# Layer-2 experts on one core: a slot's weights split into two parts, each handed over by its own semaphore

## The chip, the cores and the metric

The kernel runs on one core of a Trainium2 chip. The metric is the device time of one execution in microseconds (us), lower is better. The engines that matter here are TensorE (PE, matrix products), VectorE (DVE), ScalarE (ACT), GpSimd (POOL) and SyncE (SP, which issues most of the transfers).

## The reference, cut to what matters

The program is a stack of four layers of attention and feed-forward on 2048 tokens of 256 values. The change is in the feed-forward of layer 2, a mixture of experts: one shared expert for all tokens, and seven routed experts of which each token goes to two.

```python
def _L2_ffn_ref(x, sg, su, sd, rg, ru, rd, wr, rb):
    H, I, E_ROUTED, TOP_K = (256, 704, 7, 2)
    def _expert(h, g, u, d):
        return jnp.einsum('...i,hi->...h', jax.nn.silu(h @ g.T) * (h @ u.T), d)
    shared_out = _expert(x, sg, su, sd)
    logits = x @ wr.T + rb
    probs = jax.nn.softmax(logits, axis=-1)
    scores, idx = jax.lax.top_k(probs, TOP_K)
    scores = scores / scores.sum(axis=-1, keepdims=True)
    w = jnp.sum(scores[..., None] * jax.nn.one_hot(idx, E_ROUTED, dtype=x.dtype), axis=-2)
    out = shared_out
    for e in range(E_ROUTED):
        out = out + w[..., e:e + 1] * _expert(x, rg[e], ru[e], rd[e])
    return out
```

An expert thus has an input side (g and u, 256 to 2 x 704) and an output side (d, 704 to 256).

## The kernel before

The whole network is one program of stages with a barrier of all engines between them; the changed function `experts` (tag `f`, `gated=True`) is the stage of layer 2, from 1615 to about 2072 us of the profiled execution. Nothing else in the program calls it.

**Tiles.** Tokens are worked on in tiles of 128. The stage handles 54 tiles in a fixed order, numbered n: tiles 0 to 6 are the shared expert's on the first 7 token tiles (`OWN`), tiles 7 to 44 are routed tiles (`TILES` = 38; the tokens sorted by expert and padded to whole tiles), and tiles 45 to 53 (`LAST`) are the shared expert's again, on the other 9 token tiles. How many routed tiles an expert gets is known only at run time: VectorE makes a table `ends` (7 plus the number of routed tiles up to and with expert e) and a table `tile_e` (the expert of each routed tile). The kernel's inputs give the experts 0 to 6 in turn 9, 8, 5, 2, 5, 3 and 6 tiles; the first six of these counts can be read from the times at which GpSimd was released.

**Weights.** An expert's weights come in one transfer of 128 x 4352 values into one buffer, `w_stage`. Each is then split into a high and a low part (a rounded copy, and the difference to it), since a product is made of three matmuls: high x high, high x low, low x high. `w_split` has two slots (`SLOTS` = 2), used in turn. Columns 0 to 2815 (`WIN`) are the input side, 2816 to 4351 (1536 columns) the output side. The weights are made ready nine times, split(0) to split(8): split(0) is the shared expert, split(e + 1) routed expert e, split(8) the shared expert again. Three engines take part:

- SyncE (`load_weights`, L1829 to L1833) issues load s into `w_stage` when split(s - 1) is done (`w_ready`).
- GpSimd (`split`, L1858 to L1869) waits for load s, then for the slot, then copies (L1867, CAST) and subtracts (L1869, TENSOR_TENSOR). The slot is free when the last tile of the expert two before has been through its output product: `down_ps`, which TensorE raises once for each tile, has reached `ends` of that expert.
- TensorE (`project_in`, L2199) waits, ahead of the input products of a tile, for the `w_ready` of its expert (L2206).

**TensorE's order.** One loop, written out by hand, one turn for each n:

```python
for n in range(-3, ALL):
    if routed(n + 3):
        turn_x(n + 3)
    if 0 <= n + 2 < ALL and not (gated and n + 2 == 0):
        project_in(n + 2)
    if 0 <= n + 1 < ALL:
        turn_h(n + 1)
    if n >= 0:
        project_out(n)
```

`turn_x` is two transposes (L2184), `project_in` three parts of six matmuls (L140 to L142), each part raising `in_ps`, `turn_h` six transposes (L2231), `project_out` seventeen matmuls (L2241 to L2247), the last of which raises `down_ps`. The input products of a tile thus run two turns ahead of its output products. TensorE works through its instructions strictly in this order, so a wait at one of them holds all behind it. VectorE, ScalarE and the tiles' transfers (4 buffers each way) follow the same order of n.

**The stage's two ends.** At its start, GpSimd issues 32 scattering transfers that sort the tokens by expert (L1879) between split(0) and split(1), and the first routed tile waits for them. At its end, GpSimd issues 32 gathering transfers (L1889) as soon as the last routed tile's result has been stored, while TensorE works on tiles 45 to 53; VectorE adds the gathered rows to the result.

Of the kernel before, what the change touches and what calls it, by code (L numbers as in the profile page):

```python
# [5 lines left out]
F32 = mybir.dt.float32  # L6
F32R = mybir.dt.float32r
BF16 = mybir.dt.bfloat16
I32 = mybir.dt.int32
# [1736 lines left out]
def experts(nc, sh, d, tag, layer, width, gated):  # L1746

    with ExitStack() as ctx:
        def sb(name, shape, dt=F32):
            return ctx.enter_context(nc.sbuf_tensor(f"{tag}_{name}", shape, dt))  # L1750
# [18 lines left out]
        if not gated:  # L1769
# [13 lines left out]
        first, second, chosen = sb("first", [P, NT, NE]), sb("second", [P, NT, NE]), sb("chosen", [P, NT, NE])  # L1783
        totals, pos = sb("totals", [P, P]), sb("pos", [P, NT, NE])
        n_tiles, before, ends, ends_f = sb("n_tiles", [P, NE]), sb("before", [P, NE, NE]), sb("ends", [P, NE], I32), sb("ends_f", [P, NE])
        starts, picked = sb("starts", [P, NE]), sb("picked", [P, 2, NT, NE])
        passed, tile_e_f, tile_e = sb("passed", [P, TILES, NR - 1]), sb("tile_e_f", [P, TILES]), sb("tile_e", [P, TILES], I32)
        dest_f, dest = sb("dest_f", [P, 2, NT]), sb("dest", [P, 2, NT], I32)
# [5 lines left out]
        y_second = spare.rearrange("p (t d) -> p t d", d=D)  # L1794
        (s_loaded, stats, stats_ready, rstd_ready, xn_ready, ms_ready, rms_ready, t_ready, xnT_ps, xnT_high, xnT_kept, logits_ps,
         iota_ready, tri_ready, step, top_ready, exp_ready, chosen_ready, totals_ps, totals_ready, rank_ps, table_ready, route_ready,
         wts_ready, wtsT_ps, wtsT_ready, bias_ps, bias_read, b1_ps, b1_ready, w_loaded, w_taken, w_high, w_ready, wr_high, wr_ready,
         turned_ps, xT_high, xT_ready, in_ps, act_ready, h_ready, hT_ps, hT_high, hT_ready, down_ps, y_ready, summed,
         *slots) = semaphores(
            nc, ctx, tag, "s_loaded stats stats_ready rstd_ready xn_ready ms_ready rms_ready t_ready xnT_ps xnT_high xnT_kept "  # L1800
            "logits_ps iota_ready tri_ready step top_ready exp_ready chosen_ready totals_ps totals_ready rank_ps table_ready "
            "route_ready wts_ready wtsT_ps wtsT_ready bias_ps bias_read b1_ps b1_ready w_loaded w_taken w_high w_ready wr_high wr_ready "
            "turned_ps xT_high xT_ready in_ps act_ready h_ready hT_ps hT_high hT_ready down_ps y_ready summed "
            + " ".join([f"xs_loaded{i}" for i in range(XB)] + [f"y_stored{i}" for i in range(YB)]))
        xs_loaded, y_stored = slots[:XB], slots[XB:]
# [41 lines left out]
        @block.gpsimd  # L1847
        def _(pool):
            pool.iota(iota_i[:], [[1, TILES]], base=0, channel_multiplier=0).then_inc(iota_ready, 1)
            pool.affine_select(out=tri[:], in_=sh.ones[:], compare_op=ALU.is_gt, fill=0.0, base=0,  # L1850
                               pattern=[[1, P]], channel_multiplier=-1).then_inc(tri_ready, 1)
            for g in range(NT // GROUP):
                layernorm_pool(pool, sh, stats_ready, rstd_ready, g, n=GROUP)
                if not gated:
                    pool.wait_ge(ms_ready, g + 1)
                    pool.tensor_tensor(rms[:], ms[:], sh.minus_half[:], ALU.pow).then_inc(rms_ready, 1)

            def split(s):  # L1858
                pool.wait_ge(w_loaded, 16 * s + 16)
                if gated and s == SLOTS:  # L1860
                    pool.wait_ge(down_ps, OWN)
                elif s >= SLOTS:
                    e = s - SLOTS - (1 if gated else 0)
                    pool.wait_ge(down_ps, pool.value_load(ends[0:1, e:e + 1], min_val=OWN + 1, max_val=OWN + TILES))
                pool.sem_inc(w_taken, 1)
                k = s % SLOTS
                pool.tensor_copy(w_split[:, k, 0], w_stage[:]).then_inc(w_high, 1)  # L1867
                pool.wait_ge(w_high, s + 1)
                pool.tensor_tensor(w_split[:, k, 1], w_stage[:], w_split[:, k, 0].bitcast(F32), ALU.subtract).then_inc(w_ready, 1)  # L1869

            pool.wait_ge(xn_ready, NT // GROUP)
            split(0)
            if not gated:
                split(1)
            pool.wait_ge(sh.zeroed, 16)
            pool.wait_ge(route_ready, 1)
            for t in range(NT):
                for k in range(2):
                    pool.indirect_dma_start(out=sh.x_sorted[:, :], out_offset=bass.IndirectOffsetOnAxis(ap=dest[:, k, t:t + 1], axis=0),  # L1879
                                            in_=xn[:, t], in_offset=None).then_inc(scattered, 16)  # L1880
            pool.wait_ge(table_ready, 1)
            for s in range(1 if gated else 2, SEQ):
                split(s)
            pool.wait_ge(w_ready, SEQ)
            for i in range(YB):
                pool.wait_ge(y_stored[i], 16 * len(range(i, TILES, YB)))
            for t in range(NT):
                for k, into in enumerate((xn, y_second)):
                    pool.indirect_dma_start(out=into[:, t], out_offset=None, in_=sh.y_sorted[0:TILES * P, :],  # L1889
                                            in_offset=bass.IndirectOffsetOnAxis(ap=dest[:, k, t:t + 1], axis=0))\  # L1890
                        .then_inc(gathered[t // (NT // GQ)], 16)

        @block.vector
        def _(dve):
# [82 lines left out]
            def route():  # L1977
                dve.wait_ge(rank_ps, 1)
                rank = route_p[:, P:2 * P].rearrange("p (t e) -> p t e", e=NE)
                count = route_p[:, 2 * P:2 * P + NE]  # L1980
                link(dve.tensor_scalar(n_tiles[:], count, 1.0 / P, (P / 2 - 0.5) / P, ALU.mult, ALU.add))
                link(dve.tensor_scalar(n_tiles[:], n_tiles[:], ROUND, None, ALU.add))
                link(dve.tensor_scalar(n_tiles[:], n_tiles[:], ROUND, 1.0, ALU.subtract, ALU.max))
                link(dve.tensor_tensor(before[:], upto[:], n_tiles[:].unsqueeze(1).to_broadcast([P, NE, NE]), ALU.mult))
                link(dve.tensor_reduce(ends_f[:], before[:], AX.X, ALU.add))
                link(dve.tensor_tensor(starts[:], ends_f[:], n_tiles[:], ALU.subtract))
                link(dve.scalar_tensor_tensor(pos[:], starts[:].unsqueeze(1).to_broadcast([P, NT, NE]), float(P), rank, ALU.mult, ALU.add))
                dve.tensor_tensor(picked[:, 0], first[:], pos[:], ALU.mult)
                link(dve.tensor_tensor(picked[:, 1], second[:], pos[:], ALU.mult))
                link(dve.tensor_reduce(dest_f[:], picked[:], AX.X, ALU.add))  # L1990
                dve.tensor_copy(dest[:], dest_f[:]).then_inc(route_ready, 1)
                dve.tensor_scalar(ends[:], ends_f[:], float(OWN), None, ALU.add)
                link(dve.tensor_tensor(passed[:], iota_t[:].unsqueeze(2).to_broadcast([P, TILES, NR - 1]),
                                       ends_f[:, 0:NR - 1].unsqueeze(1).to_broadcast([P, TILES, NR - 1]), ALU.is_ge))
                link(dve.tensor_reduce(tile_e_f[:], passed[:], AX.X, ALU.add))
                dve.tensor_copy(tile_e[:], tile_e_f[:]).then_inc(table_ready, 1)
# [178 lines left out]
        def _(pe):  # L2175
# [8 lines left out]
                    ins = pe.transpose(turned_p[:, c * P:(c + 1) * P], xs[:, r % XB, c * P:(c + 1) * P], sh.ident[:])  # L2184
                ins.then_inc(turned_ps, 1)

            slot = {}

            def w_in(n, k, hl, part):
                at = k * PER  # L2190
# [8 lines left out]
            def project_in(n):  # L2199
                if routed(n):  # L2200
                    r = n - OWN
                    e = pe.value_load(tile_e[0:1, r:r + 1], min_val=0, max_val=NR - 1)
                    s = e + (1 if gated else 0)
                    slot[n] = s % SLOTS
                    pe.wait_ge(w_ready, s + 1)
                    pe.wait_ge(xT_ready, r + 1)  # L2206
                    x = [[xT[:, r % 2, hl, c * P:(c + 1) * P] for hl in range(2)] for c in range(KD)]
                else:
                    if n in (0, OWN + TILES):
                        pe.wait_ge(w_ready, 1 if n == 0 else SEQ)  # L2210
                    t = own_tile(n)
                    x = [[xnT[:, hl, c, t * P:(t + 1) * P] for hl in range(2)] for c in range(KD)]
                for part in range(N_IN):
                    if gated:
                        if n and part != 1:
                            pe.wait_ge(h_ready, 2 * (n - 1) + part // 2 + 1)
                        out = bank[part][:, 0:512 if part < 2 else PER - 1024]
                    else:
                        if n >= 2:
                            pe.wait_ge(act_ready, n - 1)  # L2220
                        out = bank[n % 2][:]
                    product_split(pe, out, x, [[w_in(n, c, hl, part) for hl in range(2)] for c in range(KD)]).then_inc(in_ps, 1)
# [10 lines left out]

            def project_out(n):
                pe.wait_ge(hT_ready, HT_PARTS * (n + 1))
                if n >= 2:
                    pe.wait_ge(y_ready, n - 1)
                out = y_p[n % 2][:, 0:D]
# [937 lines left out]
```

## Time and profile before

| | us |
|---|---|
| median of 3 runs | 2456.48 |
| lowest and highest run | 2456.41 and 2458.32 |
| the profiled execution | 2459.02 |
| its span, first to last instruction | 2457.3 |
| TensorE busy in the span | 2039.8 (83%) |
| VectorE busy | 1511.4 (62%) |
| ScalarE busy | 1114.1 (45%) |
| GpSimd busy | 907.4 (37%) |
| mean granted clock of TensorE, share of full speed | 0.910 |

All times of the trace count from the start of the span. The profiled execution is 2.54 us above the median, so a sum made against it is carried to the median by taking off those 2.54 us. "Granted clock" is the share of full speed (2.4 GHz) that the chip gave TensorE: 1.00 is 2.4 GHz, 0.50 is 1.2 GHz, and a figure between is a mean over a stretch with both. In a row of the timeline the first number is the start and the second the duration, and the bracket at its end is how long the engine had been idle before and what released it. Matmuls overlap, so their cost is read from start to start. A unit "q" behind an engine's name (SPq, PEldq) is its instruction queue.

### The profile page before, as it was taken

The numbers are of one execution on the slowest core, as the hardware profiler recorded it, in microseconds if no ns is written. First come the engines' busy times: TensorE is split into PE (matmuls) and PEld (weight loads), VectorE is DVE, ScalarE is ACT, GpSimd is POOL, SyncE is SP. The second block draws the span as 40 slices with busy tenths as digits, with TensorE's granted clock in tenths as the row PEclk, the third lists the DMA queues.
The fourth block names the chain that finished last, engine by engine and source line by source line (L and its number), as shares of the span: only waits on it lengthen the run. The fifth ranks groups of instructions, "written<-read, shape, count | busy, mean of one in ns | idle before, by whom it ended". The sixth has DMA issues, their size and how long they took to land. (4 is left out here: it accounts for less than half of the span.)

```text
span 2457.3 us, 37428 instructions
## 1 busy us (share of the span) xinstructions
PE 2039.8 (83%) x12676; PEld 1720.3 (70%) x12676; DVE 1511.4 (62%) x3480; ACT 1114.1 (45%) x2445; POOL 907.4 (37%) x696
## 2 busy tenths in 40 slices
PE   3898963548999989999969997967997897885895
PEld 3887851336777777777749786756997897775684
DVE  4889857846888877777647014573443445554565
ACT  2777743435767767777620542312332232221342
POOL 3656632334544545454410000027224435120762
PEclk8999986768999999999989999968998998887898
DMA  5000010020000000000027001012222303310223
GB/s 178 14 14 14 10 46 0 0 79 9 5 10 5 5 27 5 10 5 5 1 76 239 0 0 52 9 73 88 99 76 101 108 28 113 128 44 35 84 96 144
DMA packets 52567, 125.21 MB, mean 51 GB/s; under 512 B 13028, under 2 KB 28525, under 8 KB 49078
## 3 DMA queue, kind: packets, MB, share of 16 engines
q1 hardware_dynamic: 35222, 95.02, 11.2%
q0 software_dynamic: 6816, 18.62, 2.4%
q10 hardware_dynamic: 10368, 9.44, 1.2%
q8 instruction: 99, 1.62, 0.3%
q14 instruction: 62, 0.51, 0.1%
HBM read 99.59 MB, written 23.48 MB: 50 GB/s over the span
## 5 line engine op out<-in xcount | busy, mean ns | idle before, releaser
L940 POOL TENSOR_TENSOR c_probs<-c_probs,c_rsums 128x1024 f32<-128x1024 f32 x128 | 242.3, 1894 | 259.6 <-DVE c_rsums L1026 259.6
L116 POOL TENSOR_TENSOR rstd<-var,minus_half 128x2 f32<-128x2 f32 (+2 forms) x44 | 37.9, 862 | 558.1 <-DVE var L104 558.1
L1030 DVE TENSOR_TENSOR c_probsT<-bank,c_probsT 128x1024 fp32r<-128x1024 f32 x128 | 156.2, 1220 | 138.0 <-ACT c_probsT L1146 137.8
L1141 ACT ACTIVATE c_probs<-bank,c_negmax 128x512 f32<-128x512 f32 x256 | 174.5, 685 | 44.9 <-DVE c_negmax L1022 44.2
L1146 ACT ACTIVATE c_probsT<-bank 128x1024 fp32r<-128x1024 f32 x128 | 131.3, 1026 | 83.0 <-PE bank L1280 83.0
L294 POOL TENSOR_TENSOR a_probs<-a_probs,a_rsums 128x1024 f32<-128x1024 f32 x64 | 121.7, 1902 | 100.9 <-DVE a_rsums L365 100.9
L1022 DVE TENSOR_REDUCE c_negmax<-bank 128x2 f32<-128x1024 f32 x128 | 156.1, 1220 | 3.1 <-PE bank L1271 1.1
L1280 PE MATMUL bank<-ident,c_probs 128*128 128x128 f32 x1024 | 136.9, 278 | 15.5 <-POOL c_probs L940 8.2
L1295 PE MATMUL bank<-c_probsT,c_v 128*128 128x256 f32 x1024 | 140.9, 291 | 9.7 <-DVE c_probsT L1030 3.9
L1295 PEld LDWEIGHTS bank<-c_probsT,c_v 128*128 128x128 f32 x1024 | 128.9, 193 | 20.3 <-issue 11.9
L1280 PEld LDWEIGHTS bank<-ident,c_probs 128*128 128x128 f32 x1024 | 114.6, 143 | 33.0 <-issue 20.7
L452 ACT ACTIVATE a_probs<-a_sm,a_negmax 128x256 f32<-128x256 f32 x256 | 126.4, 497 | 0.0
L1271 PE MATMUL bank<-c_k,c_q 64*128 64x512 f32 x768 | 124.7, 430 | 1.5 <-DVE c_k L989 1.5
L2025 DVE TENSOR_TENSOR f_h<-bank,f_act_out 128x512 f32<-128x512 f32 x54 | 37.4, 692 | 135.3 <-PE bank L142 135.2
L140 PE MATMUL bank<-f_w_split,f_xT 128*128 x228 | 90.8, 398 | 20.9 <-POOL f_w_split L1869 20.9
L542 PE MATMUL bank<-ident,a_probs 128*128 128x128 f32 x512 | 73.2, 290 | 36.0 <-POOL a_probs L294 30.6
L1867 POOL CAST f_w_split<-f_w_stage 128x4352 fp32r<-128x4352 f32 x9 | 34.4, 3822 | 179.1 <-PE bank L2243 175.3
L369 DVE TENSOR_TENSOR a_probsT<-bank,a_probsT 128x1024 fp32r<-128x1024 f32 x64 | 78.1, 1220 | 35.7 <-ACT a_probsT L459 35.6
L2241 PE MATMUL bank<-f_w_split,f_hT 128*128 (+1 forms) x324 | 96.9, 299 | 2.2 <-DVE f_hT L2047 2.2
L459 ACT ACTIVATE a_probsT<-bank 128x1024 fp32r<-128x1024 f32 x64 | 65.7, 1026 | 70.5 <-PE bank L542 69.5
L357 DVE CUSTOM_DVE_ANT_0 a_sm<-bank,a_lowered 128x256 f32<-128x256 f32 x256 | 92.7, 418 | 3.9 <-PE bank L528 3.9
L542 PEld LDWEIGHTS bank<-ident,a_probs 128*128 128x128 f32 x512 | 61.1, 149 | 42.8 <-POOL a_probs L294 38.4
(490 smaller groups left out, 6115.0 us busy)
## 6 DMA issues: line engine op xcount, KB each, us to landing
f_w_stage<-in_L_w SPq DMA_DIRECT2D x9, 2176.0 KB, 7.8
d_pieces<-in_L_tw SPq DMA_DIRECT2D x32, 512.0 KB, 4.5
h_w_stage<-in_L_w SPq DMA_DIRECT2D x8, 1024.0 KB, 6.9
x_sorted<-zero SPq DMA_DIRECT2D x1, 4864.0 KB, 20.0
y_sorted<-f_y ACTq DMA_DIRECT2D x38, 128.0 KB, 1.7
f_xs<-x_sorted ACTq DMA_DIRECT2D x34, 128.0 KB, 2.0
c_w_stage<-in_L_w SPq DMA_DIRECT2D x8, 512.0 KB, 4.1
c_ctxT<-in_ctxT SPq DMA_DIRECT2D x16, 256.0 KB, 2.7
```

The source lines that it names most:

```text
L294: pool.tensor_tensor(both, both, rsums[:, U % 4].rearrange("p a t -> p (a t)").unsqueeze(2).to_broadcast([P, 2 * TPB, S]), ALU.mult).then_ ...
L452: act.activation(probs[:, U % NB, a, t], sm[:, U % 3, a, t], ACT.Exp, bias=negmax[:, U % 4, a, t:t + 1], accum_out=sums[:, U % 4, a, t:t + ...
L542: ins = pe.transpose(turned_p[:, a, at:at + P], probs[:, U % NB, a, t, c * P:(c + 1) * P], sh.ident[:])
L940: pool.tensor_tensor(probs[:, U % NB], probs[:, U % NB], rsums[:, U % 4].unsqueeze(2).to_broadcast([P, 2, SK]), ALU.mult)\
L1022: dve.tensor_reduce(negmax[:, U % 4], s_p[U % 2], AX.X, ALU.max, negate=True).then_inc(max_ready, 1)
L1030: dve.tensor_tensor(probsT[:, :, 1, U % TPB], turned_p, probsT[:, :, 0, U % TPB].bitcast(F32), ALU.subtract)\
L1141: act.activation(probs[:, U % NB, par], s_p[U % 2][:, par], ACT.Exp, bias=negmax[:, U % 4, par:par + 1], accum_out=sums[:, U % 4, par:par ...
L1146: act.activation(probsT[:, :, 0, U % TPB], turned_p, ACT.Copy).then_inc(probsT_high, 1)
L1271: ins = pe.matmul(s_p[U % 2][:, par], q[rows, a, m, t * P:(t + 1) * P], k[rows, b, m], start=(n == 0), stop=(n == 2))
L1280: ins = pe.transpose(turned_p[:, par, c * P:(c + 1) * P], probs[:, U % NB, par, c * P:(c + 1) * P], sh.ident[:])
L1295: ins = pe.matmul(values_p[:, par * S:(par + 1) * S], v[:, i % 2, kt, 2 * m + par], probsT[:, par, hl, :, kt * P:(kt + 1) * P], start=(kt ...
L2241: pe.matmul(out, high, w_out(n, c, 0), start=(c == 0), stop=False)
```

## The change

Each split is made in two parts. The input side (columns 0 to 2815) is copied and subtracted first and raises a new semaphore, `w_in_ready`; the output side (1536 columns) follows and raises `w_ready`. For the input side GpSimd now waits only until the slot's last user has had its input products (`in_ps`, three for each tile, against a new table `in_ends`), and for the output side until it has had its output products (`down_ps`, as before). TensorE waits for `w_in_ready` ahead of a routed tile's input products, and, new, for `w_ready` ahead of each routed tile's output products. The loads are issued as before, after `w_ready`.

```diff
+        in_ends = sb("in_ends", [P, NE], I32)
...
             def split(s):
                 pool.wait_ge(w_loaded, 16 * s + 16)
-                if gated and s == SLOTS:
+                k, e = s % SLOTS, s - SLOTS - 1
+                if s == SLOTS:
+                    pool.wait_ge(in_ps, N_IN * OWN)
+                elif s > SLOTS:
+                    pool.wait_ge(in_ps, pool.value_load(in_ends[0:1, e:e + 1], min_val=N_IN * (OWN + 1), max_val=N_IN * (OWN + TILES)))
+                pool.sem_inc(w_taken, 1)
+                pool.tensor_copy(w_split[:, k, 0, 0:WIN], w_stage[:, 0:WIN]).then_inc(w_high, 1)
+                pool.wait_ge(w_high, 2 * s + 1)
+                pool.tensor_tensor(w_split[:, k, 1, 0:WIN], w_stage[:, 0:WIN], w_split[:, k, 0, 0:WIN].bitcast(F32), ALU.subtract)\
+                    .then_inc(w_in_ready, 1)
+                if s == SLOTS:
                     pool.wait_ge(down_ps, OWN)
-                elif s >= SLOTS:
-                    e = s - SLOTS - (1 if gated else 0)
+                elif s > SLOTS:
                     pool.wait_ge(down_ps, pool.value_load(ends[0:1, e:e + 1], min_val=OWN + 1, max_val=OWN + TILES))
                 pool.sem_inc(w_taken, 1)
-                k = s % SLOTS
-                pool.tensor_copy(w_split[:, k, 0], w_stage[:]).then_inc(w_high, 1)
-                pool.wait_ge(w_high, s + 1)
-                pool.tensor_tensor(w_split[:, k, 1], w_stage[:], w_split[:, k, 0].bitcast(F32), ALU.subtract).then_inc(w_ready, 1)
+                pool.tensor_copy(w_split[:, k, 0, WIN:WCOLS], w_stage[:, WIN:WCOLS]).then_inc(w_high, 1)
+                pool.wait_ge(w_high, 2 * s + 2)
+                pool.tensor_tensor(w_split[:, k, 1, WIN:WCOLS], w_stage[:, WIN:WCOLS], w_split[:, k, 0, WIN:WCOLS].bitcast(F32),
+                                   ALU.subtract).then_inc(w_ready, 1)
...
                 dve.tensor_scalar(ends[:], ends_f[:], float(OWN), None, ALU.add)
+                dve.tensor_scalar(in_ends[:], ends_f[:], float(N_IN), float(N_IN * OWN), ALU.mult, ALU.add)
...
             def project_in(n):
-                    e = pe.value_load(tile_e[0:1, r:r + 1], min_val=0, max_val=NR - 1)
+                    e = expert[n] = pe.value_load(tile_e[0:1, r:r + 1], min_val=0, max_val=NR - 1)
...
-                    pe.wait_ge(w_ready, s + 1)
+                    pe.wait_ge(w_in_ready, s + 1)
...
-                        pe.wait_ge(w_ready, 1 if n == 0 else SEQ)
+                        pe.wait_ge(w_in_ready, 1 if n == 0 else SEQ)
...
             def project_out(n):
                 pe.wait_ge(hT_ready, HT_PARTS * (n + 1))
+                if routed(n):
+                    pe.wait_ge(w_ready, expert[n] + 2)
+                elif n in (0, OWN + TILES):
+                    pe.wait_ge(w_ready, 1 if n == 0 else SEQ)
```

GpSimd's queue at split(2) and split(3), the first that wait for a slot. The names in the brackets are those that earlier stages gave to the same semaphores; before, `a_probsT_ready` stands for `w_loaded`, `e1_s_ps` for `down_ps` and `a_att_ready` for `w_high`. Before:

```order
L1867 CAST f_w_split<-f_w_stage 128x4352 [waits a_probsT_ready,e1_s_ps]
L1869 TENSOR_TENSOR f_w_split<-f_w_stage,f_w_split 128x4352 [waits a_att_ready]
L1864 TENSOR_LOAD f_ends [waits a_probsT_ready]
L1864 ISA x2
L1867 CAST f_w_split<-f_w_stage 128x4352 [waits e1_s_ps]
L1869 TENSOR_TENSOR f_w_split<-f_w_stage,f_w_split 128x4352 [waits a_att_ready]
```

The same place in the changed kernel, where `e1_v_ready` stands for `in_ps` and `e1_max_ready` for `down_ps`:

```order
L1867 CAST f_w_split<-f_w_stage 128x2816 [waits a_probsT_ready,e1_v_ready]
L1869 TENSOR_TENSOR f_w_split<-f_w_stage,f_w_split 128x2816 [waits a_att_ready]
L1876 CAST f_w_split<-f_w_stage 128x1536 [waits e1_max_ready]
L1878 TENSOR_TENSOR f_w_split<-f_w_stage,f_w_split 128x1536 [waits a_att_ready]
L1865 TENSOR_LOAD f_in_ends [waits a_probsT_ready]
L1865 ISA x2
L1867 CAST f_w_split<-f_w_stage 128x2816 [waits e1_v_ready]
L1869 TENSOR_TENSOR f_w_split<-f_w_stage,f_w_split 128x2816 [waits a_att_ready]
L1874 TENSOR_LOAD f_ends
L1874 ISA x2
L1876 CAST f_w_split<-f_w_stage 128x1536 [waits e1_max_ready]
L1878 TENSOR_TENSOR f_w_split<-f_w_stage,f_w_split 128x1536 [waits a_att_ready]
```

Two instructions for each split have become four, the wait for `down_ps` has moved from the first of them to the third, and a second table is read.

TensorE's queue where a routed tile's input products end and another's output products begin. Before:

```order
L142 MATMUL bank<-f_w_split,f_xT 128x384
L2231 MATMUL bank<-ident,f_h 128x128 [waits e1_gate_ready,e1_q_ready]
L2231 MATMUL bank<-ident,f_h 128x128 x5
L2241 ISA [waits e1_max_ready,e1_gate_ready]
L2241 MATMUL bank<-f_w_split,f_hT 128x256
```

In the changed kernel (`a_x_done` stands for `w_ready`):

```order
L142 MATMUL bank<-f_w_split,f_xT 128x384
L2242 MATMUL bank<-ident,f_h 128x128 [waits e1_s_ps,e1_gate_exp]
L2242 MATMUL bank<-ident,f_h 128x128 x5
L2256 ISA [waits e1_exp_ready,a_x_done,e1_s_ps]
L2256 MATMUL bank<-f_w_split,f_hT 128x256
```

No matmul has moved; the first instruction of `project_out` waits for three semaphores where it waited for two.

## Rows read from the trace of the kernel before

**Rows 1.** Waits from 1560 to 2040 us: us in total, times, longest.

```profile
POOL f_w_split L1867 <- PE bank L2243: 175.3, 7, 47.5
...
PE bank L140 <- POOL f_w_split L1869: 20.9, 3, 13.4
```

**Rows 2.** Timeline of TensorE: start, duration, what, idle before and releaser.

```profile
1716.66 0.38 PE L2184 MATMUL bank<-ident,f_xs 128*128 128x128 f32 x2
1717.88 0.49 PE L140 MATMUL bank<-f_w_split,f_xT 128*128 x1 [0.84 <-POOL f_w_split L1869]
...
1744.84 0.38 PE L2184 MATMUL bank<-ident,f_xs 128*128 128x128 f32 x2
1744.98 0.48 PE L140 MATMUL bank<-f_w_split,f_xT 128*128 x1
...
1748.92 0.82 PE L2231 MATMUL bank<-ident,f_h 128*128 128x128 f32 x6
...
1880.31 0.38 PE L2184 MATMUL bank<-ident,f_xs 128*128 128x128 f32 x2
1894.07 0.79 PE L140 MATMUL bank<-f_w_split,f_xT 128*128 x1 [13.38 <-POOL f_w_split L1869]
...
1900.81 0.82 PE L2231 MATMUL bank<-ident,f_h 128*128 128x128 f32 x6
...
1903.50 0.38 PE L2184 MATMUL bank<-ident,f_xs 128*128 128x128 f32 x2
...
1950.92 0.38 PE L2184 MATMUL bank<-ident,f_xs 128*128 128x128 f32 x2
...
1966.28 0.38 PE L2184 MATMUL bank<-ident,f_xs 128*128 128x128 f32 x2
```

**Rows 3.** Timeline of GpSimd, the splits 1 and 5.

```profile
1704.22 3.82 POOL L1867 CAST f_w_split<-f_w_stage 128x4352 fp32r<-128x4352 f32 x1
...
1880.65 3.81 POOL L1867 CAST f_w_split<-f_w_stage 128x4352 fp32r<-128x4352 f32 x1 [20.38 <-PE bank L2243]
1884.54 9.34 POOL L1869 TENSOR_TENSOR f_w_split<-f_w_stage,f_w_split 128x4352 fp32r<-128x4352 f32 x1
```

**Rows 4.** Windows: us, busy by engine, granted clock, DMA share, GB/s.

```profile
1731.00:1880.30 149.30, 149.30 (x950) 136.54 (x950) 70.78 (x177) 50.44 (x110) 40.21 (x6) 1.00 0.24 84
...
1894.00:1903.50 9.50, 9.43 (x41) 8.30 (x42) 2.37 (x6) 1.91 (x4) 0.00 (x0) 0.67 0.65 248
```

**Rows 5.** Groups of GpSimd by form: busy us, mean ns, idle before.

```profile
L1869 POOL TENSOR_TENSOR f_w_split<-f_w_stage,f_w_split 128x4352 fp32r<-128x4352 f32 x9 | 85.5, 9505 | 0.7
...
L2356 POOL TENSOR_TENSOR h_w_split<-h_w_stage,h_w_split 128x2048 fp32r<-128x2048 f32 x8 | 36.4, 4549 | 0.6
L1867 POOL CAST f_w_split<-f_w_stage 128x4352 fp32r<-128x4352 f32 x9 | 34.4, 3822 | 179.1 <-PE bank L2243 175.3 <-DVE f_xn L110 3.8
...
L2354 POOL CAST h_w_split<-h_w_stage 128x2048 fp32r<-128x2048 f32 x8 | 15.1, 1892 | 14.9 <-DMA h_w_stage<-in_L_w 14.9
```

**Rows 6.** DMA issues of the page: count, KB each, us to landing.

```profile
f_w_stage<-in_L_w SPq DMA_DIRECT2D x9, 2176.0 KB, 7.8
```

**Rows 7.** TensorE's queue on lines 2202 and 2243: ns minimum, median, maximum.

```profile
L2202 PEldq TENSOR_LOAD <-f_tile_e x38: 297/299/497, 1714.8 to 1991.3; - x38
...
L2243 PEldq FUSED_REGOPS  x10: 46/46/46, 1871.3 to 1948.7; - x10
```

**Rows 8.** Timelines of GpSimd and VectorE at the start of the stage.

```profile
1636.96 9.39 POOL L1869 TENSOR_TENSOR f_w_split<-f_w_stage,f_w_split 128x4352 fp32r<-128x4352 f32 x1
...
1637.87 8.52 DVE L1938 CAST f_iota_t<-f_iota_i 128x38 f32<-128x38 int32 x1
...
1652.00 0.29 DVE L1954 TENSOR_TENSOR f_logits<-bank,f_small 128x128 f32<-128x128 f32 x1 [4.58 <-PE bank L131]
```

**Rows 9.** Timeline, TensorE at the first routed tile's transposes.

```profile
1707.67 0.69 PE L2184 MATMUL bank<-ident,f_xs 128*128 128x128 f32 x2 [10.27 <-DMA f_xs<-x_sorted]
```

**Rows 10.** Timeline of GpSimd at the first gathering transfer.

```profile
2020.19 1.02 POOL L1889 DMA_INDIRECT f_xn<-y_sorted,f_dest  x1 [33.31 <-DMA y_sorted<-f_y]
```

More of the change, by code:

```diff
@@ L1796, in experts @@
          iota_ready, tri_ready, step, top_ready, exp_ready, chosen_ready, totals_ps, totals_ready, rank_ps, table_ready, route_ready,
-         wts_ready, wtsT_ps, wtsT_ready, bias_ps, bias_read, b1_ps, b1_ready, w_loaded, w_taken, w_high, w_ready, wr_high, wr_ready,
+         wts_ready, wtsT_ps, wtsT_ready, bias_ps, bias_read, b1_ps, b1_ready, w_loaded, w_taken, w_high, w_in_ready, w_ready, wr_high, wr_ready,
          turned_ps, xT_high, xT_ready, in_ps, act_ready, h_ready, hT_ps, hT_high, hT_ready, down_ps, y_ready, summed,
@@ L1801, in experts @@
             "logits_ps iota_ready tri_ready step top_ready exp_ready chosen_ready totals_ps totals_ready rank_ps table_ready "
-            "route_ready wts_ready wtsT_ps wtsT_ready bias_ps bias_read b1_ps b1_ready w_loaded w_taken w_high w_ready wr_high wr_ready "
+            "route_ready wts_ready wtsT_ps wtsT_ready bias_ps bias_read b1_ps b1_ready w_loaded w_taken w_high w_in_ready w_ready wr_high wr_ready "
             "turned_ps xT_high xT_ready in_ps act_ready h_ready hT_ps hT_high hT_ready down_ps y_ready summed "
@@ L2185, in turn_x @@
                 ins.then_inc(turned_ps, 1)
-            slot = {}
+            slot, expert = {}, {}
             def w_in(n, k, hl, part):
```

## The prediction

> **What bounds the kernel now.** I read the waits first, over the expert stage of layer 2 alone, since the change touches nothing else. TensorE waits for GpSimd's split of the weights three times, 20.9 us together, 13.4 at the longest [rows 1]; GpSimd in its turn is released seven times by a tile's last output product [rows 1]. That is a ring: slot free, split, products. Then I read TensorE's timeline turn by turn. From 1731 to 1880 us TensorE is busy 149.30 of 149.30 us at a granted clock of 1.00 [rows 4]: there TensorE alone sets the pace. Its turns start at 1744.84 and, 20 turns later, at 1880.31 [rows 2], so a routed turn takes 135.47 / 20 = 6.77 us. Whatever a turn takes above that is a stall, and as the turns follow each other strictly, each stall is on the path.
>
> Which turns? A turn starts with its two transposes (0.14 us: 1744.84 to 1744.98) and the input products of the tile two ahead.
> - Turn 5 (tile 7, the first routed one) should start its products at 1716.66 + 0.14 = 1716.80 and does at 1717.88, released by the split [rows 2]: 1.08 us.
> - Turn 29 (tile 31, the first of expert 4) lasts from 1880.31 to 1903.50 [rows 2], 23.19, so 16.42 us too long. Expert 3 has two tiles only, just TensorE's lead: expert 2's last output products end with turn 28, only then GpSimd starts (1880.65 [rows 3]), and TensorE's very next work needs the result. It waits 13.38 us and then runs cold: its input products take 1900.81 - 1894.07 = 6.74 us where they took 1748.92 - 1744.98 = 3.94 in a warm turn [rows 2], with a granted clock of 0.67 over that stretch [rows 4], a mixture of 1.2 and 2.4 GHz. So 2.80 of the 16.42 us is clock.
> - Turn 37 (tile 39, the first of expert 6) lasts from 1950.92 to 1966.28 [rows 2], 15.36, so 8.59 us too long. Expert 5 has three tiles, so split 7 could start at the end of turn 35, one full turn (6.77 us) before its result was needed.
>
> Together 1.08 + 16.42 + 8.59 = 26.09 us. All this is the same mechanism: a split of 13.4 us (1880.65 to 1884.54 + 9.34 = 1893.88 [rows 3]) has to fit between the last output product of one expert and the first input product of the expert two later, and a short expert between them leaves no room.
>
> **The change part by part.**
>
> *The two parts' lengths.* A copy takes 3.822 us for 4352 columns and 1.892 for 2048, a subtraction 9.505 and 4.549 [rows 5], so 0.838 and 2.151 ns a column with a small fixed cost. Between a copy and its subtraction lie 1884.54 - 1880.65 - 3.81 = 0.08 us [rows 3]. The input part: 1.892 + 768 x 0.838 / 1000 = 2.54, then 0.08, then 4.549 + 768 x 2.151 / 1000 = 6.20, together 8.8 us. The output part: 1.46 + 0.08 + 3.45 = 5.0 us. With the seam, a whole split is 13.9 instead of 13.4: 0.5 us more of GpSimd, which is idle for 175.3 us in front of these splits [rows 1]. That idle time covers it, so I cost it at nothing.
>
> *When each part can start.* I follow the ring in the new time, in which turn 29 starts at T = 1880.31 - 1.08 = 1879.23 and each later turn 6.77 after the last. An input part needs its load landed (7.8 us after the issue [rows 6], which follows the split before), and the input products of the slot's last tile, which end 0.14 + 3.94 = 4.08 us into the turn two before its output products.
> - Split 1: starts at 1704.22 [rows 3], behind the scatter, unchanged. Input part ready at 1713.0, needed at 1716.8: 3.8 us to spare, stall gone.
> - Split 4's output part starts when turn 23 ends, T - 5 x 6.77 = 1845.4 (expert 2 has the five tiles behind it), and ends at 1850.4; load 5 has landed at 1858.2.
> - Split 5 (expert 4): slot's last input products in turn 26, T - 3 x 6.77 + 4.08 = 1863.0. Input part 1863.2 to 1872.0; needed at T + 0.14 = 1879.4. **7.4 us to spare** where 13.38 were missing. Output part from 1879.4 to 1884.4, needed in turn 31 by `project_out`, at T + 13.5 + 4.6 = 1897.4: 13 to spare.
> - Split 6 (expert 5): load lands at 1892.2, input part to 1901.0, needed in turn 34 at T + 33.9 = 1913.1; output part done at 1906.4.
> - Split 7 (expert 6): load lands at 1914.2, input part to 1923.0, needed in turn 37 at T + 54.2 + 0.1 = 1933.5: 10.5 to spare. Here the load, not the slot, comes last. Output part from the end of turn 35 (T + 47.4 = 1926.6) to 1931.6, needed some 20 us later.
> - Split 8: done by about 1954, needed at about 1974. The splits 2 and 3 serve experts behind 9 and 8 tiles and have tens of us.
>
> So all three stalls go, with TensorE's own turns next in line, and the term is the whole **-26.1 us**: 1.08, 16.42, 8.59.
>
> *The new wait on TensorE.* Ahead of 38 routed `project_out` stands one wait more, against expert + 2. Queued behind it are the seventeen output products and every later turn. It is satisfied long before in each case above. What is left is the cost of the instruction. The queue already reads a table entry for each of the 38 tiles, 299 ns each [rows 7], and TensorE still has no gap in 149.30 us [rows 4]: the queue runs ahead of the array. Lower bound 0. Upper bound, if it were wholly exposed, one register operation of 46 ns [rows 7] for each: 38 x 0.046 = 1.7 us. I take 0, because the larger table read is hidden at the same rate, and keep 1.7 for the range.
>
> *The other additions.* GpSimd reads a second table entry for each split from the third on: taken like TensorE's, 0.3 us, 0.5 at most [rows 7], against spare times of 7 us and more. VectorE gets one small operation for `in_ends`, under 0.3 us (one of 128x128 took 0.29 [rows 8]), after the sorted positions have been handed over. It delays own tiles before 1697 at most; TensorE then waits 10.27 us for the scattered rows anyway [rows 9], which covers it. Were that cover gone it would cost its 0.3.
>
> *The start of the stage.* Split 0 in four pieces meets VectorE. The rows show a tiny conversion of 38 columns that took 8.52 us, from 1637.87 to 1646.39, while GpSimd's subtraction ran from 1636.96 to 1646.35 [rows 8]. The masks that depend on it take about 1 us more; the logits come at 1652.00 [rows 8]. The Trainium skill says of this (SBUF — State Buffer, section SBUF: two separate sides) that VectorE and GpSimd share a pair of ports as an exclusive lock, held for the whole instruction; this trace agrees, with the conversion ending 0.04 us after the subtraction. By that rule four shorter instructions let VectorE in earlier, or make it queue four times; the second is a rival below.
>
> *What happens to the gain later.* The stage ends with TensorE on tiles 45 to 53 and, beside it, the gathering transfers, which begin at 2020.19 when the last routed result has been stored [rows 10]. Both hang on turn 44, so both move by 26.1. Behind lies a barrier; the last stage moves as one.
>
> **Sum.** 2459.02 - 26.1 = 2432.9 for an execution like the profiled one; that one lay 2.54 above the median, so 2430.4.
>
> **The rivals.**
>
> *Part of the stalls stays (about 2446).* If the input part could not start before the output products after all, for example because the load or GpSimd's own order held it back, only its shorter length would count: 13.4 - 8.8 = 4.6 us at each of the two long stalls, plus the 1.08. That is 10.3 us, 2446.2. It decides when split 5's input part starts later than 1870.6, which is 7.4 us later than I work out, and even a load that took 7.8 + 4.8 = 12.6 us [rows 6] would delay nothing yet, since load 5 lands 4.8 before the slot is free. Little speaks for it.
>
> *The gain is swallowed at the stage's end (about 2455).* If the gather hung on something that doesn't move, the barrier would stay. Against: GpSimd waited 33.31 us for the store of the last routed tile before it [rows 10].
>
> *Slower: the clock falls under unbroken work (2460 and far above).* The turns from 1717 to about 2040 would now be one run without a gap, over 320 us, where the longest so far is some 160. If the chip took the clock to 1.2 GHz in it, a turn would cost up to 6.77 us more; four such turns (26.1 / 6.77 = 3.9) eat the gain, six give 2430.4 + 40.6 = 2471. What speaks for it: no stretch that long is in the trace. Against: 149.30 us at 1.00 with no gap [rows 4]; the clock was low only after idle time. The Trainium skill (TensorE: Matmul & The Clock Gate, section What's actually happening) has it the same way, activity releasing the throttle; no run here shows it for 320 us.
>
> *Slower by routing: VectorE queues behind each of split 0's four pieces.* The pieces start 3.9 us before the old subtraction, at 1633.1, and end by 1647.0, so the masks are made by about 1648, before the logits at 1652.00 [rows 8]. Only beyond that, and beyond the 10.27 us of [rows 9], would it cost anything. I give it no time of its own.
>
> **How the numbers follow.** All stalls gone: 0.91. Part stays: 0.04. Swallowed: 0.02. Slower: 0.03. The likeliest gives 2430.4. Around it: up to 1.7 for the new wait; 1.9 us between the three runs of before; and up to 2.8 either way for what a cold start costs, since later stages have waits too and 2.80 is what one took here. Upwards 1.7 + 1.9 + 2.0, downwards 1.9 + 2.0: 2426.5 to 2436. The rivals' 0.09 stay outside. 0.2% of this kernel, 4.9 us, is about what a measurement can tell from no change. The first two cases are faster by more (0.95), the third within (0.02), the fourth slower (0.03).
>
> **What would show it.** In the profile after: no wait of TensorE for either subtraction of `w_split`; the routed turns at 6.77 us through turns 29 and 37; granted clock 1.00 from 1731 to 1990; split 5's first copy released by an input product near 1863; copies of 2.5 and 1.5 us, subtractions of 6.2 and 3.4; the first gathering transfer near 1994. Wrong would be: a wait at `project_out` for the output part, a turn above 6.82 us throughout (the new wait is exposed), a stall left at turn 29, or an end of the stage that moved by less than its turns.

## The result: 2424.72 us, and the profile after

| | before | after |
|---|---|---|
| median, us | 2456.44 (4 runs, 2451.29 to 2458.32) | 2424.72 (4 runs, 2424.10 to 2425.26) |
| profiled execution, us | 2459.02 | 2424.84 |
| its span, us | 2457.3 | 2423.1 |

The ratio is 0.9873, with a 95% interval of 0.9857 to 0.9890: the changed kernel is faster, by 31.7 us between the medians where 26.0 were forecast. The measured time lies 1.8 us below the range (2426.5 to 2436.0).

The waits in the expert stage, from 1690 to 1990 us of the changed kernel (who waits for whom: us in total, times, longest):

```profile
POOL f_w_split L1867 <- PE bank L142: 88.3, 4, 34.4
...
POOL f_w_split L1867 <- DMA f_w_stage<-in_L_w: 26.2, 3, 9.7
POOL f_w_split L1876 <- PE bank L2258: 21.4, 3, 7.1
...
PE bank L2195 <- DMA f_xs<-x_sorted: 9.0, 1, 9.0
```

Against [rows 1]: TensorE's wait for a split (20.9 us) has no row any more. GpSimd's first copy is now released by an input product (L142) or by the load, and its second copy (L1876) by an output product. The wait for the scattered rows is TensorE's only one left in this stretch.

The timeline of TensorE at turn 29, where it had waited 13.38 us [rows 2]; L2195 is the line of `turn_x`, L2242 that of `turn_h`:

```profile
1873.79 0.38 PE L2195 MATMUL bank<-ident,f_xs 128*128 128x128 f32 x2
1873.93 0.48 PE L140 MATMUL bank<-f_w_split,f_xT 128*128 x1
...
1877.82 0.82 PE L2242 MATMUL bank<-ident,f_h 128*128 128x128 f32 x6
1880.48 0.38 PE L2195 MATMUL bank<-ident,f_xs 128*128 128x128 f32 x2
```

No bracket, so no idle time: turn 29 is a turn like any other. But it takes 1880.48 - 1873.79 = 6.69 us, not 6.77, and its input products 1877.82 - 1873.93 = 3.89, not 3.94 [rows 2]. That difference runs through all routed turns.

GpSimd at the splits 5, 6 and 7:

```profile
1858.09 2.54 POOL L1867 CAST f_w_split<-f_w_stage 128x2816 fp32r<-128x2816 f32 x1 [12.36 <-PE bank L142]
1860.71 6.29 POOL L1869 TENSOR_TENSOR f_w_split<-f_w_stage,f_w_split 128x2816 fp32r<-128x2816 f32 x1
1874.12 1.47 POOL L1876 CAST f_w_split<-f_w_stage 128x1536 fp32r<-128x1536 f32 x1 [7.12 <-PE bank L2258]
1875.67 3.50 POOL L1878 TENSOR_TENSOR f_w_split<-f_w_stage,f_w_split 128x1536 fp32r<-128x1536 f32 x1
1888.85 2.54 POOL L1867 CAST f_w_split<-f_w_stage 128x2816 fp32r<-128x2816 f32 x1 [9.67 <-DMA f_w_stage<-in_L_w]
...
1911.91 2.54 POOL L1867 CAST f_w_split<-f_w_stage 128x2816 fp32r<-128x2816 f32 x1 [9.14 <-PE bank L142]
```

The input part of split 5 is done at 1867.0 and needed at 1873.93: 6.9 us to spare. Split 6 waits for its load. For split 7 the row names an input product; its load was issued at 1902.80 and took 8.4 us in that stretch, while the slot's last input products (tile 35, turn 33) had ended near 1904.7, so it was the load, as worked out.

The windows of the changed kernel (us, busy of PE, PEld, DVE, ACT, POOL, granted clock, DMA share, GB/s):

```profile
1704.50:1713.30 8.80, 8.79 (x43) 7.76 (x44) 2.79 (x7) 2.29 (x5) 8.72 (x3) 0.75 0.15 43
1713.00:1990.00 277.00, 277.00 (x1776) 253.91 (x1775) 130.90 (x327) 93.20 (x202) 100.21 (x31) 1.00 0.26 92
```

277 us of TensorE without a gap, at a granted clock of 1.00, the full 2.4 GHz.

Where did the 34.2 us between the two spans go? The stage's first load and the next stage's first load, in the kernel before:

```profile
1615.78 0.34 SPq L1836 DMA_DIRECT2D f_wr<-in_L_wr  x1
...
2072.24 0.33 SPq L2528 DMA_DIRECT2D g_wl<-in_L_wl  x1
```

The same in the changed kernel, with TensorE's first routed transposes between them:

```profile
1613.94 0.34 SPq L1837 DMA_DIRECT2D f_wr<-in_L_wr  x1
...
1704.51 0.48 PE L2195 MATMUL bank<-ident,f_xs 128*128 128x128 f32 x1 [9.01 <-DMA f_xs<-x_sorted]
...
2039.45 0.33 SPq L2543 DMA_DIRECT2D g_wl<-in_L_wl  x1
```

Ahead of the stage 1.84 us, behind it (2457.3 - 2072.24) - (2423.1 - 2039.45) = 1.41, in code that the change doesn't touch. In the stage 456.46 - 425.51 = 30.95. Of these, 1.32 lie ahead of the first routed transposes (1707.67 [rows 9], now 1704.51) and **29.63** behind, where 26.1 were forecast.

### The profile page after: what moved, and what is told of

Read it like the earlier page. It is cut to its first block and busy times, and to the rows that moved or that the text cites. A ratio compares the mean times of both kernels' runs of the same rounds, so it can differ in the third digit from the quotient of the medians.

```text
span 2423.1 us, 37468 instructions
## 1 busy us (share of the span) xinstructions
PE 2021.9 (83%) x12669; PEld 1705.4 (70%) x12676; DVE 1510.8 (62%) x3481; ACT 1115.2 (46%) x2445; POOL 912.1 (38%) x714
## 3 DMA queue, kind: packets, MB, share of 16 engines
q8 instruction: 99, 1.62, 0.3%
## 5 line engine op out<-in xcount | busy, mean ns | idle before, releaser
L140 PE MATMUL bank<-f_w_split,f_xT 128*128 x228 | 88.5, 388 | 0.0
L141 PE MATMUL bank<-f_w_split,f_xT 128*128 x228 | 85.4, 374 | 0.0
```

## The experiments

The total of one run moves by several us for reasons outside the stage: 23 later executions of the kernel before spread from 2449.09 to 2463.36. So beside each median I read from each trace the **routed stretch**: from the first routed transposes to the next stage's first load. It was 364.57 us before and 334.94 after. I also read the time of the input products of a routed tile, of an own tile, and of the output products (start to start, the median over turns at full clock).

**Is the difference a trait of the program or of one execution?** Both kernels were run again, unchanged.

> The kernel before, unchanged, traced a second time. In the first trace its routed turns of TensorE took 6.77 us and the attention of layer 0 took 3.4 us longer up to 160 us than in the trace of the changed kernel. Theory A (both are traits of one execution or one chip): routed turns near 6.69 here, and layer 0 as in the trace after. Theory B (both are traits of the program): 6.77 again, time ratio 1.000 with the kernel before.

Measured: ratio 1.0005 (0.9993 to 1.0016), median 2455.46; routed turn 6.77 again, routed stretch 363.70. Its span is 4.6 us shorter than in the first trace, 3.1 of them gone before the expert stage begins. So the turn's length belongs to the program (theory B), and the drift in other stages to the execution (theory A).

> The changed kernel, unchanged, beside runs of the kernel before on the same chip. Theory A (the stalls are worth 26.1 us and the other 5.6 came from elsewhere, not from the change): 26 us faster than the runs of before taken beside it, ratio 0.9894. Theory B (the change itself is worth 31.7): ratio 0.987.

Measured: 2423.54 against 2455.64, ratio 0.9864 (0.9848 to 0.9880); turn 6.69, routed stretch 335.08. Theory A's ratio, 0.9894, lies outside the interval, and theory B's, 0.987, inside it: the change is worth more than the stalls.

**What makes a routed turn 0.08 us shorter?** No matmul was changed. What did move is memory: the new table `in_ends` takes 32 bytes in each partition and was allotted ahead of `xs`, `xT`, `h`, `hT` and others. The kernel before got an unused tile there:

```diff
         n_tiles, before, ends, ends_f = sb("n_tiles", [P, NE]), ...
+        unused = sb("unused", [P, NE], I32)
```

> The kernel before, with one unused tile of 32 bytes a partition at the place of in_ends, so that all tiles behind it (xs, xT, h, hT, y) lie where they lie in the changed kernel. Theory C (the faster routed turn comes from where the operands lie): turns of 6.69 us, three stalls kept, about 3.3 us faster than before, 2453. Theory A or B of the other runs: 6.77 as before, no difference.

Measured: ratio 0.9979 (0.9967 to 0.9990), median 2451.12; turn 6.69, routed stretch 361.38, the three stalls still there. Its timeline of TensorE at a turn in the middle (L2185 `turn_x`):

```profile
1772.15 0.38 PE L2185 MATMUL bank<-ident,f_xs 128*128 128x128 f32 x2
1776.18 0.82 PE L2232 MATMUL bank<-ident,f_h 128*128 128x128 f32 x6
1778.84 0.38 PE L2185 MATMUL bank<-ident,f_xs 128*128 128x128 f32 x2
```

1778.84 - 1772.15 = 6.69. A tile that nothing reads makes the kernel before faster. Now the opposite, the changed kernel without the shift:

```diff
-        in_ends = sb("in_ends", [P, NE], I32)
...
         y = sb("y", [P, YB, D])
+        in_ends = sb("in_ends", [P, NE], I32)
```

> The changed kernel with in_ends allotted behind all other tiles of the stage, so that these lie as in the kernel before. Theory C: routed turns back at 6.77 us, about 3.3 us slower than the changed kernel. If placement doesn't matter: the same time as the changed kernel.

Measured: median 2430.05, ratio 0.9892 (0.9876 to 0.9909) to before; turn 6.77, no stall, routed stretch 338.30. Its timeline:

```profile
1774.25 0.38 PE L2195 MATMUL bank<-ident,f_xs 128*128 128x128 f32 x2
1778.33 0.82 PE L2242 MATMUL bank<-ident,f_h 128*128 128x128 f32 x6
1781.03 0.38 PE L2195 MATMUL bank<-ident,f_xs 128*128 128x128 f32 x2
```

1781.03 - 1774.25 = 6.78. The four kernels make a square, routed stretch in us (one trace where one figure stands; differences are between means):

| | tiles where they were | tiles 32 bytes on | difference |
|---|---|---|---|
| one-piece splits | 364.57 and 363.70 | 361.38 | -2.8 |
| two-piece splits | 338.30 | 334.94 and 335.08 | -3.3 |
| difference | -25.8 | -26.4 | |

The hand-over in two parts is worth 25.8 to 26.4 us wherever the tiles lie, and the 32 bytes 2.8 to 3.3 us in either kernel. Both are shown. The medians of the whole program (2455.64 and 2451.12; 2430.05 and 2423.54) give 25.6 and 27.6 us for the hand-over, and 4.5 and 6.5 for the 32 bytes; the surplus over the stretch is no larger than the drift of the other stages, and is not assigned.

**Whose place is it?** Three more placements of unused bytes in the kernel before, and one in the changed kernel.

> The kernel before with an unused tile of 64 bytes a partition at the place of in_ends, where 32 bytes took the routed turn from 6.77 to 6.69 us. If the speed goes by the operands' start modulo 64 bytes: 6.77 again, input products 3.94, output products 2.12. If any move helps, or a larger period counts: something else, 6.69 for instance.

> The kernel before with the unused 32 bytes behind xs and xT and ahead of act_out, h, hT and y. If TensorE's own operands count, the input products (from xT) stay at 3.94 us and the output products (from hT) go to 2.09. If what the other engines read and write beside it counts, the input products change too, to 3.89.

> The kernel before with the unused 32 bytes ahead of hT and y alone; xs, xT, act_out and h stay. If the output products' speed goes by hT's own place (TensorE reads its stationary operand there): output products 2.09 us, routed input products 3.94, own input products 3.81. If it goes by where the neighbours' operands lie (act_out, h, written by ScalarE and VectorE meanwhile): 2.12 as before, and own input products unchanged too.

> The changed kernel with 32 more unused bytes a partition ahead of act_out, h, hT and y: xs and xT lie 32 bytes behind their place in the kernel before, the others 64 bytes. If each operand's own place counts, the best of what was seen adds up: routed input products 3.89 us (as with xT at +32), output products 2.07 and own input products 3.79 (as with the others at +64); a routed turn of 6.67 instead of 6.69, about 1.2 us over the stage, too little to tell in the total. If the places count only together, the input products go back to 3.94.

The three in the kernel before were executed once each (2452.04, 2449.94 and 2447.55 us), which says nothing of the total. Measured in the traces, with those above:

| kernel | `xT` moved by, bytes | `hT` moved by, bytes | routed input, us | own input, us | output, us | routed turn, us |
|---|---|---|---|---|---|---|
| before, before_again, after_last | 0 | 0 | 3.94 | 3.81 | 2.12 | 6.77 |
| before_pad, after, after_again | 32 | 32 | 3.89 | 3.84 | 2.09 | 6.69 |
| before_pad64 | 64 | 64 | 3.94 | 3.79 | 2.07 | 6.72 |
| before_pad_h | 0 | 32 | 3.93 | 3.84 | 2.09 | 6.73 |
| before_pad_hT | 0 | 32, `h` 0 | 3.94 | 3.79 | 2.09 | 6.73 or 6.75 |
| after_pad | 32 | 64 | 3.89 | 3.79 | 2.09 | 6.69 |

The routed input products go with `xT`, TensorE's stationary operand in them: 3.94 at 0 and 64 (3.93 in one), 3.89 at 32. The output products go with `hT`: 2.12 at 0, 2.09 at 32. But the two kernels at 64 differ (2.07 and 2.09), and the own input products change though their operands, `xnT` and `w_split`, lie ahead of every inserted tile and never moved. `before_pad64` thus met its forecast in the input products (3.94) and missed it in the output products and the turn, and `before_pad_hT` missed it in the own input products (3.79, not 3.81). So an operand's own place is not all of it; where other tiles lie counts too. Which tiles, and with what period, stays open: no operand was moved alone, and the nearest to it is `hT` together with `y`.

The traces tell a little more of where the time lies (start to start, medians). Behind the first of the seventeen output products, the starts lie 116 to 125 ns apart in the kernel before, in a pattern that repeats every six matmuls, and 117 or 118 ns apart throughout in the changed kernel: the difference runs through the group and is not one wait. Of the eighteen own input products only the first ten differ between placements (by up to 11 ns), and the last eight agree within 3 ns. The hoped-for sum in `after_pad` came for two of the three figures; its time, 2428.01 (ratio 0.9871, 0.9850 to 0.9892), tells nothing from the changed kernel's.

**Which half of the change pays?** Both halves have the tiles where the changed kernel has them. First the slot freed in two parts, handed over whole:

```diff
-                    pe.wait_ge(w_in_ready, s + 1)
+                    pe.wait_ge(w_ready, s + 1)
...
-                if routed(n):
-                    pe.wait_ge(w_ready, expert[n] + 2)
-                elif n in (0, OWN + TILES):
-                    pe.wait_ge(w_ready, 1 if n == 0 else SEQ)
```

> One half of the change alone: the slot is freed in two parts (GpSimd splits the input part early), but TensorE waits for the whole split (w_ready) ahead of the input products, and not again ahead of the output products. By the ring worked out in the prediction: turn 5 waits for the end of split 1, 1.6 us; turn 29 waits for split 5's output part, which can only start at the end of turn 28: 5.1 us, and up to 2.8 for the cold clock; turn 37 nothing, since 5.1 is under one turn. So 6.7 to 9.5 us slower than the changed kernel, 2431 to 2434. If the wait that counts were the hand-over and not the slot: nearly all three stalls back, 2450.

Its timeline at the turns 5 and 29:

```profile
1713.64 0.52 PE L140 MATMUL bank<-f_w_split,f_xT 128*128 x1 [1.65 <-POOL f_w_split L1878]
...
1874.03 0.38 PE L2195 MATMUL bank<-ident,f_xs 128*128 128x128 f32 x2
1879.52 0.79 PE L140 MATMUL bank<-f_w_split,f_xT 128*128 x1 [5.11 <-POOL f_w_split L1878]
1885.62 0.82 PE L2242 MATMUL bank<-ident,f_h 128*128 128x128 f32 x6
1888.28 0.38 PE L2195 MATMUL bank<-ident,f_xs 128*128 128x128 f32 x2
```

1.65, 5.11 and nothing at turn 37, as worked out. Turn 29 took 14.25 us, 7.56 too many; its input products ran 6.10 us instead of 3.89, so 2.21 of that is clock. The routed stretch is 344.09, 9.1 us above the changed kernel, inside the 6.7 to 9.5 expected. The median, 2438.48 (ratio 0.9939, 0.9919 to 0.9960), is not: it lies 13.8 us above the changed kernel's, outside the 2431 to 2434 expected. The rest lies outside the stretch, and I can't assign it: behind the stage this trace spends 387.9 us, and the two traces of the changed kernel 383.7 and 387.1.

Then the slot freed whole, handed over in two:

```diff
-                if s == SLOTS:
-                    pool.wait_ge(in_ps, N_IN * OWN)
-                elif s > SLOTS:
-                    pool.wait_ge(in_ps, pool.value_load(in_ends[0:1, e:e + 1], ...
+                if s == SLOTS:
+                    pool.wait_ge(down_ps, OWN)
+                elif s > SLOTS:
+                    pool.wait_ge(down_ps, pool.value_load(ends[0:1, e:e + 1], ...
...
-                if s == SLOTS:
-                    pool.wait_ge(down_ps, OWN)
-                elif s > SLOTS:
-                    pool.wait_ge(down_ps, pool.value_load(ends[0:1, e:e + 1], ...
```

> The other half alone: the split waits for the whole slot (down_ps, as before), but hands over the input part first. By the ring: turn 5 free; turn 29 waits 8.9 us and up to 2.8 for the clock; turn 37 waits 8.9 - 6.8 = 2.1 and perhaps some clock. So 11 to 15 us slower than the changed kernel, 2436 to 2440. If only the hand-over mattered: the time of the changed kernel, 2424.

Its timeline at the turns 29 and 37 (L2191 `turn_x`):

```profile
1872.53 0.38 PE L2191 MATMUL bank<-ident,f_xs 128*128 128x128 f32 x2
1881.78 0.79 PE L140 MATMUL bank<-f_w_split,f_xT 128*128 x1 [8.87 <-POOL f_w_split L1869]
...
1889.76 0.38 PE L2191 MATMUL bank<-ident,f_xs 128*128 128x128 f32 x2
...
1939.23 0.60 PE L140 MATMUL bank<-f_w_split,f_xT 128*128 x1 [2.29 <-POOL f_w_split L1869]
```

Waits of 8.87 and 2.29 where 8.9 and 2.1 were expected. The routed stretch is 349.32, 14.3 above the changed kernel; median 2437.66, ratio 0.9939 (0.9920 to 0.9958). This is the prediction's first rival, made as a kernel; what it priced at 26.1 - 10.3 = 15.8 us of stalls left is 14.3 here. Against `before_pad`, which has the same placement, freeing in two alone is worth 361.38 - 344.09 = 17.3 us and handing over in two alone 12.1, where both together are worth 26.4. Neither half alone takes the stall at turn 29 away.

**A version that goes further.** With the splits out of the way, TensorE's one wait between 1690 and 1990 us is the 9.0 us for the scattered rows, and 9 own tiles stand behind the routed ones.

```diff
-        OWN, LAST = (7, 9) if gated else (0, 0)
+        OWN, LAST = (8, 8) if gated else (0, 0)
```

> The changed kernel with 8 of the shared expert's tiles ahead of the routed ones and 8 behind (it was 7 and 9). TensorE waits some 9.0 us for the scattered rows ahead of the first routed tile; one more own tile there fills 6.5 of them and may keep the clock up, which took the turn behind the wait from 6.5 to 8.8 us. Behind, TensorE is done 6.5 us earlier, but the last gathered rows land as before, some 3.3 us ahead of its present end. Theory: 3.3 to 5.6 us faster than the changed kernel, 2418 to 2420. Rival: the gather sets the end already, nothing gained but the clock, 2422.

> Both at once: 8 own tiles ahead, and the placement of after_pad. If the two add up, a further 1.2 us at most on the time of own8: 2417 to 2419. This is the version meant to beat both kernels.

Measured: 2423.16 (ratio 0.9856, 0.9835 to 0.9878) and 2423.19 (0.9857, 0.9835 to 0.9878), beside 2428.01 (0.9871, 0.9850 to 0.9892) for `after_pad` on the same chip. That is 4.9 us less, as the theory had it, but the forecast times (2418 to 2420, and 2417 to 2419) were missed, and the intervals of the ratios overlap, so the totals don't settle it. The traces speak for the stage. The routed stretch is no fair measure here, since one own tile has left it, so I take the whole stage, from its first load to the next stage's: 419.24 and 420.06 us, where the changed kernel took 425.51 and 427.03 and `after_pad` 425.07. The timeline of VectorE at its end:

```profile
2027.07 0.42 DVE L2065 TENSOR_TENSOR X<-bank,X 128x256 f32<-128x256 f32 x1
2029.58 1.67 DVE L2080 SCALAR_TENSOR_TENSOR X<-f_xn,f_rw,X 128x256 f32<-128x256 f32 x4 [2.09 <-DMA f_w_stage<-y_sorted,f_dest]
```

Of the 6.5 us that one tile less takes, the gather now keeps 2.09: VectorE waits for its last rows. The clock was not kept up at the start: the transposes still follow an idle time of 2.96 us, and the turn behind took 8.30 us, no less than the 8.31 of `after_pad`, where that idle time is 9.6.

## Why the prediction was off, point by point

- **The stalls** (1.08, 16.42, 8.59: right). With the tiles where they were, the routed stretch fell by 364.1 (the mean of two traces) - 338.30 = 25.8 us; 26.09 had been forecast. The stalls differ a little by execution: the second trace of the kernel before has 1.62, 15.82 and 8.26, together 25.7. Without the shift the median is 2430.05 (2426.40 to 2434.91), against 2430.4 forecast; with that scatter, so close a match is in part luck.
- **The failed step: "TensorE's own turns next in line", at an unchanged 6.77 us.** The list of the change's parts had no term for the memory that the new table takes. It is a tile of 32 bytes a partition, and the sum needed: 38 routed turns x (6.77 - 6.69) = 3.0 us, measured as 2.8 and 3.3 in the square above. With that term the forecast would have been 2427.4 and the whole range 3.0 us lower, around the 2424.72 measured. The range was built from what could make the result worse (the new wait) and from scatter; it held nothing that makes a matmul faster. It also used 2.0 us for cold starts where its own text names up to 2.8; with 2.8 it would have begun at 2425.7, still above the result.
- **The rest, some 2.4 us of the 5.7,** I can't assign to the change. Between the two first traces 1.84 us lie ahead of the stage and 1.41 behind it, and `before_again` shows 3.1 us ahead of the stage between two executions of one program. The range took its scatter from three runs 1.9 us apart; 23 runs later spread over 14.
- **The parts' lengths** (2.54, 6.20, 1.46, 3.45: right but for 1% on the subtractions). Measured means are 2.54, 6.26, 1.47 and 3.50.
- **The ring** (right). Split 5's input part started at 1858.09, released by an input product, and had 6.9 us to spare (forecast 7.4). Waits of 1.65, 5.11, 8.87 and 2.29 us in the two halves came out as the same arithmetic gives (1.6, 5.1, 8.9 and 2.1).
- **The new wait at `project_out`** (taken as 0: right). `after_last` has it 38 times and turns of 6.77, like the kernel before, which has none. The table reads of GpSimd take 0.29 us and hide.
- **Split 0 in four pieces** (the rival that was given no time). VectorE did queue behind them, three times:

```profile
1635.77 4.25 DVE L1948 CAST f_iota_t<-f_iota_i 128x38 f32<-128x38 int32 x1
1640.06 1.35 DVE L1949 COPY f_iota<-f_iota_t 128x8 f32<-128x8 f32 x1
...
1641.73 3.24 DVE L1952 TENSOR_TENSOR f_upto<-f_iota 128x64 f32<-128x64 f32 x1
...
1648.75 0.29 DVE L1964 TENSOR_TENSOR f_logits<-bank,f_small 128x128 f32<-128x128 f32 x1 [3.50 <-PE bank L131]
```

  The three that took 4.25, 1.35 and 3.24 us end at 1640.02, 1641.41 and 1644.97, within 0.1 us of the ends of three of GpSimd's instructions on split 0 (1639.97, 1641.38 and 1644.88). The masks were made 3.50 us ahead of the logits, so it cost nothing.
- **The clock** (the slower rival: wrong, as forecast). 277 us without a gap ran at 1.00.
- **The gain at the stage's end** (right): the gather moved with turn 44, to 1987.69 from 2020.19 [rows 10]. About 1994 was forecast; of the 6.4 us more, 3.2 were there at the first routed transposes (1704.51 against 1707.67), and the shorter turns make the rest.

## What to carry to other kernels

When a producer waits for a buffer's last reader and a short consumer leaves no room between the two, split both the release and the hand-over by who reads which part; to place the parts, follow the ring of slot, load, split and use in numbers, since each half alone left a stall. Where a stage is a small share of the program, read the stage from the trace as well as the total: here the part ahead of it differed by 3.1 us between two executions of one program.

## What the runs showed of the hardware

The time of TensorE's matmuls at full clock depends on where tiles lie in SBUF, the memory that holds them. The group of output products (seventeen matmuls of 256 columns) took 2.12, 2.09 or 2.07 us, and the routed input products 3.94 or 3.89, by shifts of 32 and 64 bytes alone; each figure came back in every trace with the same placement (three traces of the first, and six of the second: `before_pad`, both of the changed kernel, the two halves and `own8`). The products of the own tiles, whose operands never moved, took 3.79, 3.81 or 3.84 as other tiles moved, so the place of a matmul's own operands is not the whole cause; the mechanism is not shown. I had taken a matmul's time as given by its shape and the clock.
